# Normalized 5x5 depthwise convolution: order of VectorE's transposes, place of a statistics matmul, and the queue of one reload

**Profiler page.** How to read it: one execution, slowest core, us unless ns; L and a number is a source line. 1 busy time by engine, 2 the same in 40 slices (tenths; PEclk the granted TensorE clock), 3 DMA queues, 4 the chain that set the end, 5 groups by cost and what they waited for, 6 DMA issues and landing times.

```text
span 2170.2 us, 74278 instructions
## 1 busy us (share of the span) xinstructions
PE 2121.3 (98%) x25696; PEld 1556.6 (72%) x25696; DVE 1875.1 (86%) x2731; ACT 1865.0 (86%) x3058; POOL 1495.1 (69%) x1285
## 2 busy tenths in 40 slices
PE   6999999999999999999999999999999999999997
PEld 4677777777777777777777777777777777777775
DVE  6888888888888888888888888888888888888886
ACT  5888888888888888888888888888888888889882
POOL 1667777677776677776777766777767777767775
PEclk9999999999999999999999999999999999999999
DMA  9799999999999999999999999999999999999996
GB/s 198 183 252 251 254 254 253 254 255 252 255 252 260 256 251 259 254 253 252 258 255 252 259 253 254 254 254 252 254 257 254 254 251 257 255 253 253 257 239 156
DMA packets 1114708, 538.51 MB, mean 248 GB/s; under 512 B 65968, under 2 KB 1114544, under 8 KB 1114576
## 3 DMA queue, kind: packets, MB, share of 16 engines
q1 hardware_dynamic: 1111040, 535.56, 99.1%
q10 hardware_dynamic: 3536, 1.79, 0.4%
HBM read 268.65 MB, written 268.44 MB: 247 GB/s over the span
## 4 chain that ended last, share of the span: by engine, by line
PE 72%; POOL 14%; issue 10%; ACT 1%; DVE 1%; DMA 1%; POOLq 0%; ACTq 0%; DVEq 0%
PE wide L220 53%; PE crossed L227 17%; POOL xt L447 12%; PE totals L284 2%; POOL bands L441 2%; DMA xt<-x_dram 1%; ACT u L385 0%; ACT unused L367 0%; POOLq L445 0%; DVE z L506 0%; PE wide L324 0%; DVE patches L489 0%; ACT unused L353 0%; ACTq L159 0%; DVE sums L538 0%
## 5 line engine op out<-in xcount | busy, mean ns | idle before, releaser
L220 PE MATMUL wide<-patches,bands 64*64 64x480 f32 x12288 | 1938.3, 572 | 4.4 <-DVE patches L489 2.8
L447 POOL TENSOR_TENSOR xt<-xt,z 128x532 f32<-128x532 f32 x1024 | 1337.6, 1323 | 639.9 <-DVE z L506 639.2
L220 PEld LDWEIGHTS wide<-patches,bands 64*64 64x64 f32 x12288 | 989.2, 132 | 229.2 <-issue 7.7
L227 PE MATMUL crossed<-patches,bands 64*64 64x128 f32 x12288 | 1005.6, 273 | 14.4 <-DVE z L506 1.7
L227 PEld LDWEIGHTS crossed<-patches,bands 64*64 64x64 f32 x12288 | 766.5, 132 | 310.0 <-issue 260.0
L497 DVE STREAM_TRANSPOSE z<-wide 128x960 f32<-128x960 f32 x512 | 605.7, 1183 | 200.7 <-PE wide L220 187.2
L489 DVE STREAM_TRANSPOSE patches<-u 128x1216 f32<-128x1216 f32 x512 | 718.4, 1403 | 1.3 <-ACT u L385 1.2
L367 ACT ACTIVATE unused<-xt,minus_mean 128x1024 f32<-128x1024 f32 x512 | 589.1, 1151 | 22.1
L385 ACT ACTIVATE u<-xt,shift,scale 128x1024 f32<-128x1024 f32 x512 | 594.2, 1233 | 4.4 <-DVE shift L478 3.8
L353 ACT ACTIVATE unused<-xt 128x1024 f32<-128x1024 f32 x504 | 535.4, 1062 | 23.8 <-DMA xt<-x_dram 6.3
L506 DVE STREAM_TRANSPOSE z<-crossed 64x256 f32<-64x256 f32 x1024 | 458.5, 448 | 38.9 <-PE crossed L227 2.7
(11 more groups left out here) (21 smaller groups left out, 126.3 us busy)
## 6 DMA issues: line engine op xcount, KB each, us to landing
xt<-x_dram SPq DMA_DIRECT2D x2040, 128.0 KB, 3.2
out_dram<-xt SPq DMA_DIRECT2D x2032, 128.0 KB, 2.7
out_dram<-xt SPq DMA_DIRECT2D x24, 64.0 KB, 1.9
xt<-x_dram ACTq DMA_DIRECT2D x8, 128.0 KB, 9.2
out_dram<-xt ACTq DMA_DIRECT2D x8, 64.0 KB, 2.1
xt<-taps_dram ACTq DMA_DIRECT2D x4, 48.0 KB
mask<-band_mask_dram ACTq DMA_DIRECT2D x1, 15.0 KB
```

Of the source, the lines that this page charges most:

```text
L220: return nc.tensor.matmul(wide[halves[half], (j * CG + c) % WIDES, 0:WIDE * BLK], weights(c, rows, shift, half), moving(j, c, rows, shift) ...
L227: return nc.tensor.matmul(crossed[halves[1 - half], (j * PAIRS + c // 2) % CROSSINGS, at:at + CROSSED * BLK], weights(c, rows, shift, half ...
L447: nc.gpsimd.tensor_tensor(result, result, z[:, c % ZR, :, 0:OUTW], ALU.add).then_inc(added, 1)
```

**Timings so far.**

| | before |
|---|---|
| time, median of 3 | 2180.22 us |
| the profiled execution's own time | 2172.82 us |
| its span in the profile | 2170.2 us |
| TensorE matmuls busy | 2121.3 us (98%) |
| VectorE busy | 1875.1 us (86%) |
| ScalarE busy | 1865.0 us (86%) |
| GpSimd busy | 1495.1 us (69%) |
| TensorE's granted clock | 0.998 of full speed |
| HBM traffic over the span | 247 GB/s |
| idle time of TensorE's weight load before `crossed` (L227) | 260.0 us, 396 times |
| idle time of GpSimd before an add, for VectorE's crossed transposes | 639.2 us |
| idle time of ScalarE for the totals (L375) | 211.4 us, 128 times |
| waits of SyncE's queue for an add, before stores | 68.9 us, 99 times |
| one step (first wide transpose of two steps, 1039.44 and 1055.94 us) | 16.5 us |

**Reference program.**

```python
def _build_rpdc_kernel(weight):
    tap = weight.reshape(C, 1, 9)[:, :, 1:]
    buf = jnp.zeros((C, 1, 25), dtype=weight.dtype)
    buf = buf.at[:, :, POS_IDX].set(tap)
    buf = buf.at[:, :, NEG_IDX].set(-tap)
    return buf.reshape(C, 1, 5, 5)

def _gn(v, G=32, eps=1e-5):
    g = v.reshape(B_, G, C_ // G, H_, W_)
    m = jnp.mean(g, axis=(2, 3, 4), keepdims=True)
    s = jnp.var(g, axis=(2, 3, 4), keepdims=True)
    return ((g - m) / jnp.sqrt(s + eps)).reshape(v.shape)

x = x + conv_general_dilated(_gn(x), kernel, window_strides=(1, 1),
                             padding=[(2, 2), (2, 2)], feature_group_count=C)
```

**Change tried.** VectorE's transposes into `patches` stand between the crossed ones and the wide ones, and run two pairs ahead where it was three. The upper half of the totals' matmuls stands in the next channel, behind its first wide matmul. The reload of the first of a step's four images is issued from GpSimd's queue, one step later in the program: a transfer behind each of the adds of channels 2 to 5, with semaphores of its own.

```diff
-AHEAD = 3
+AHEAD = 2
+FIRST_RELOAD = 2
 ...
+        first_reloaded = [sem(f"first_reloaded{k}") for k in range(SLOTS)]
 ...
                 store(t, 2)
-                reload(t, 0)
                 store(t, 3)
                 reload(t, 1)
 ...
                 if lead:
                     to_wide(j, c, lower, 0, 1, start=True)
+                if between is not None and c == EVENT + 1:
+                    between(upper)
 ...
-                if between is not None:
+                if between is not None and c == EVENT:
                     between(lower)
 ...
                     to_crossed(*two, upper, 0, 1, stop=True).then_inc(crossed_made, 1)
-                if between is not None:
-                    between(upper)
 ...
-                    channel(t * CG + c, j, c, statistics if c == EVENT and not last else None)
+                    channel(t * CG + c, j, c, statistics if not last else None)
 ...
             def sum_x(t, j, b):
-                act.wait_ge(loaded[j % SLOTS][b], ((t - j) // SLOTS + j // SLOTS + 1) * 16 * QR)
+                again = (t - j) // SLOTS + j // SLOTS
+                if b == 0 and not (isinstance(t, int) and t < SLOTS):
+                    act.wait_ge(first_reloaded[j % SLOTS], again * 16 * QR)
+                else:
+                    act.wait_ge(loaded[j % SLOTS][b], (again + 1) * 16 * QR)
 ...
+            def reload_first(t, j, i):
+                if i == 0:
+                    pool.wait_ge(stored[0], (t + 1) * 16 * QR)
+                q = QUADRANTS[i]
+                g = (t - j) // QUADS + (j + SLOTS) // QUADS
+                pool.dma_start(image(j, 0)[q * BLK:(q + 1) * BLK], x_q[g, (j + SLOTS) % QUADS, 0, q])\
+                    .then_inc(first_reloaded[j % SLOTS], 16)
+
             def quads(t, j):
                 for c in range(CG):
                     add(t, j, c)
+                    if 0 <= c - FIRST_RELOAD < QR and not (isinstance(t, int) and not 0 < t <= T - SLOTS):
+                        reload_first(t - 1, j - 1, c - FIRST_RELOAD)
 ...
-                    from_wide(t, p)
                     if not (last and ahead >= PAIRS):
                         to_patches(t + ahead // PAIRS, j + ahead // PAIRS, ahead % PAIRS)
+                    from_wide(t, p)
```

**Outcome.** The kernel now needs 1.4% more time.

The changed kernel takes 2209.78 us (median of six runs, 2205.67 to 2216.14) where the kernel before took 2180.55 us beside it: 1.0139 times as long, 95% interval 1.0120 to 1.0159. It is slower by 29 us.

What follows compares the result with a forecast made beforehand. TensorE sets the pace but waits for VectorE's crossed transposes, 2.0 of a step's 16.5 us. 96 steps gain 1.2 us (115 us), 32 lose 1.5 us (48 us): 67 us less, 2113 us, range 2045 to 2190.

Steps and rivals of the forecast that it cites:

- The step that failed most: Totals' later second half: delays scale and shift by some tenths of a us, within ScalarE's slack.
- The gain: TensorE's waits for crossed transposes: most of 2.0 us a step freed; 96 steps gain 1.2 us each, 115 us.
- The floor of 15.3 us a step: VectorE and ScalarE, each busy 14.6 us a step: about 15.3 us becomes the floor.
- The price on GpSimd: Reload issues at likely 0.8 us: plain step needs 13.8 us, one with bands 19.2; 32 steps lose 1.5 us, 48 us.
- The strongest way to the other side: GpSimd: issue holds it 1.5 us, plain step 16.6, bands 22, adds late; ends near 2240 us; slower overall 0.29.
- SyncE's queue: Load and store issues: 32 take 16.3 to 17 us, too slow; without the four reloads about 14.3 to 15.

**Why the prediction was wrong.**

**The main cause.** The later second half of the totals makes the change slower. It gives ScalarE the sums about a third of a microsecond later (its idle time for them is 1.75 us in a usual step, 1.43 us with the totals put back), so VectorE idles 0.35 us for the root in every step, right ahead of scale, patches and wide transposes, on which TensorE waits. With the totals put back and everything else changed, the kernel took 0.9976 of the time before, not 1.0139; with the reload put back instead, 1.0119. That is 1.6% of the time, or 36 us, from the place of two matmuls. With the reload on SyncE's queue in both, and beside the same runs of the kernel before, the new order took 2167.47 us without the later totals and 2197.88 us with them: 30 us. In the profiled executions a step of the new order alone is 0.18 us shorter than before, which makes 23 us less; the later totals add 0.32 us a step, 41 us; the long steps add 21 us. Together these are 39 of the 43.5 us.

**The step that failed most** said that the later totals delay scale and shift by some tenths "within ScalarE's slack". The size was right and the owner of the slack wrong. ScalarE does idle for the totals (211 us before), but the answer goes on to VectorE, and VectorE has no slack there once it does its patches transpose ahead of the wide one. In the old order the same later totals alone cost 0.19%: there VectorE had 0.33 to 0.46 us of waiting for TensorE behind scale and shift, and the delay went into that. So it is the two parts together that lose. The order alone gains 0.22%, the totals alone lose 0.19%, and together (reload as before) they lose 1.19%.

**The gain was mis-sized.** The prediction took most of TensorE's 2.0 us a step ahead of `crossed` for time to be had, 1.2 us of a step net. The order alone shortened the step by 0.18 us, from 16.52 to 16.34. TensorE waits less ahead of `crossed` (260 us before, 40 us with the order alone), but the four pairs then take 4.17, 3.71, 4.00 and 4.43 us against 3.72, 4.24, 3.72 and 4.81 before. The last of them, the one with scale, became 0.38 us shorter; the other three together became 0.20 us longer. In these three VectorE now waits for TensorE at the end of the pair, and in the second and third TensorE begins its wide matmuls without idle time, so there TensorE sets the pace. The idle time of the weight load was not the price of the wait: in the profile before it comes to 260 us ahead of `crossed`, where that of the matmuls comes to 14 us, so matmuls already begun ran on through most of it (their ends are modelled in the trace). The wait also came 396 times, not in every one of the 512 pairs. And TensorE got a new wait, ahead of `wide`, for the wide transpose that now comes behind the patches one: in one step of the order alone that transpose ends at 1020.73 us, and the weight load, idle for 0.49 us, goes on at 1020.80. The pair that this wait opens takes 4.17 us, where it took 3.72. The floor of 15.3 us a step, on which the gain rested, is worked out from no row; no run had a plain step under 16.3.

**The price on GpSimd was too high.** A transfer holds it for 0.59 us, where 0.8 was the likely case, and steps with bands are no longer than others: VectorE waited for GpSimd 0.6 us in all, where 48 us were charged. The strongest way to the other side that was named, an issue of 1.5 us and a time near 2240 us, did not happen; its own steps (96 plain steps at 0.1 us more, 32 with bands at 4.3 us more) would have made about 2330. The time came out on that side by another way.

**SyncE's queue** mattered little. The prediction held that it could not follow with all 32 issues, at 16.3 to 17 us a step (2.02 us for four make 16.2). With the order alone, all 32 issues stay on it, the step takes 16.34 us, and ScalarE waits 25.3 us for loads, 48 times: at that pace the queue nearly follows. The order with the reload on GpSimd took 0.9976, the order without it 0.9978: nothing to be had. The Trainium skill ("DMA: Bandwidth & Descriptors", section "Issuing engines are not separate DMA queues") says that transfers issued from several engines share the same DMA engines and save only time of issue. The runs agree: SyncE's 12 loads and 16 stores take 14.8 us in one step in place of 16.2 for 32, while a load issued from SyncE lands after 4.9 us in place of 3.2.

**Not foreseen: the ends of ScalarE's loop.** Its loop covers ten steps. At each of eleven ends it idles 2.4 to 4.3 us ahead of the root, and 1.75 us in a usual step. Since the root is on the path, TensorE idles as well. With the loop over 40 steps the changed kernel took 1.0052 of the time before, so these ends carry about 0.9% (0.7% by the medians, 2194.42 against 2209.78 us). With the reload put back on SyncE's queue the idle time at the ends is 2.0 to 2.5 us. The Trainium skill ("Runtime: NRT & Kernel Launch", section "Instruction fetch mechanics") says that a taken branch to a page that is not loaded makes the engine fetch it by DMA before it goes on. The trace agrees: a packet of the DMA queue that it lists as "instruction" starts within ScalarE's idle time at all eleven ends, and in 4 of 108 other steps. ScalarE goes on 1.7 to 2.1 us after that start, and with the reload put back after 1.7 to 2.2 us. What the reload on GpSimd's queue lengthens is the time until the packet starts, from 0.1 to 0.8 us to 0.7 to 2.3; why it does was not tried.

No run has both the totals put back and the longer loop, so how far the two gains add up is open. With the totals put back the steps longer than 16.9 us still exceed a plain step by 18 us in all (25 in the change), so most of the stalls at the loop's ends is left there. What the reload costs beside the totals is open: with it put back the kernel took 2197.88 us, 12 us less than the change, but the kernel before took 2173.04 us beside that one and 2180.55 us beside the change, and by the ratios it is 0.2%, within the intervals.

**What to carry to other kernels.**

A delay in a small side chain (sums to root to scale) costs nothing or everything, according to whose queue it ends in: follow it to the last engine that waits, and look for idle time there, not on the engine in between. If a change takes that idle time away in the same stroke, parts that are cheap alone become dear together, so measure them apart and together.

Idle time of the weight load is not by itself a price: 220 us less of it ahead of `crossed` shortened the steps by 23 us here. See whether the matmuls stop too. And a loop's end on an engine that feeds such a chain can be a stall on the chain, as it was here at all eleven ends.

**What the runs showed of the hardware.**

A transfer of 128 KB in runs of 512 bytes held GpSimd 0.58 us at the median (0.58 to 0.74; 0.59 in the mean), near the 0.5 us it takes on SyncE's queue.

Behind five of the eleven loop ends TensorE's granted clock fell, each time in the next step. One of them, in the changed kernel, behind ScalarE's loop end at 295 to 300 us, by stretches (length, busy us and count of TensorE, its weight load, VectorE, ScalarE and GpSimd, granted clock, DMA share, GB/s):

```profile
303.80:305.10 1.30, 1.30 (x16) 1.11 (x20) 1.24 (x3) 1.30 (x3) 0.37 (x1) 1.00 1.16 340
305.20:308.50 3.30, 3.30 (x33) 2.67 (x26) 2.11 (x2) 3.27 (x5) 3.30 (x4) 0.50 1.06 301
308.60:315.00 6.40, 6.40 (x82) 4.93 (x76) 5.05 (x7) 5.86 (x10) 4.40 (x6) 1.00 0.99 247
```

After 3.24 us of idle time TensorE began again at full clock, fell to the lower level (0.50, that is 1.2 GHz) 1.4 us later, and had 2.4 GHz back 3.4 us after that. The step in which it fell took 18.37 us, 1.7 us more than a plain one; five such steps make 8.5 us. A stall of TensorE can cost again after it is over.
